# Slots' normalising in the scan moved from VectorE to ScalarE, and the second batch of tokens in the dispatch from POOL to ScalarE

### Which function is being tuned?

```python
def _L0_ffn_ref(x, norm_g, norm_b, slot_g, slot_b, scale, slot_embeds, Wg, bg, Wu, bu, Wd, bd):
    x = _layernorm(x, norm_g, norm_b)
    se = _layernorm(slot_embeds, slot_g, slot_b) * scale          # 16 experts x 64 slots x 128
    logits = jnp.einsum('bnd,esd->bnes', x, se)
    dispatch = jax.nn.softmax(logits, axis=1)
    combine = jax.nn.softmax(logits.reshape(x.shape[0], x.shape[1], -1), axis=-1)
    slots = jnp.einsum('bnd,bnes->besd', x, dispatch)
    ...
    return jnp.einsum('bns,bso->bno', combine, eout)

x = x + _L0_attn_a_ref(_layernorm(x, axis=-1), ...)               # the scan
x = x + _L0_ffn_ref(_layernorm(x, axis=-1), ...)
x = x + _L0_attn_b_ref(_layernorm(x, axis=-1), ...)
x = x + _L0_ffn_ref(_layernorm(x, axis=-1), ...)
```

### What was edited?

In the scan the four scalings of tile 1, the four of tile 2 and the fold matrix of tile 3 go from VectorE to ScalarE, between its `state_part` and its `x_tanh`. ScalarE computes scale * x + bias, so VectorE forms the bias -mean * scale once, in tile 0. In the dispatch ScalarE normalises the groups 4 to 7, after it has written the high parts of groups 0 to 3 and ahead of `row(0)`; POOL only splits. The lines that allot semaphores are left out below.

```diff
@@ -177,10 +177,8 @@
     def wait_normalised(self, eng, g):
         if g < 2:
             eng.wait_ge(self.by_dve, g + 1)
-        elif g < self.HALF:
+        else:
             eng.wait_ge(self.by_act, g - 1)
-        else:
-            eng.wait_ge(self.by_pool, g - self.HALF + 1)
 
     def normalise_on_vector(self, g):
         for n in range(self.G):
...
@@ -195,13 +193,6 @@
             last = self.nc.scalar.activation(self.xn[:, g, n, 1:DM], self.xf[:, t, 1:DM], ACT.Identity,
                                              scale=self.c.s[:, t:t + 1], bias=self.shift[:, t:t + 1])
         last.then_inc(self.by_act, 1)
-
-    def normalise_on_gpsimd(self, g):
-        for n in range(self.G):
-            t = g * self.G + n
-            last = self.nc.gpsimd.tensor_scalar(self.xn[:, g, n, 1:DM], self.xf[:, t, 1:DM], self.c.mean[:, t:t + 1],
-                                                self.c.s[:, t:t + 1], ALU.subtract, ALU.mult)
-        last.then_inc(self.by_pool, 1)
 
     def split_on_gpsimd(self, pool, g):
         tiles = slice(g * self.G, (g + 1) * self.G)
...
@@ -1008,6 +999,8 @@
                 tokens.normalise_on_scalar(g)
             for g in range(tokens.HALF):
                 tokens.high(act, g, LB[g])
+            for g in range(tokens.HALF, tokens.NG):
+                tokens.normalise_on_scalar(g)
             row(0)
             for n in range(STEPS):
                 p, u = n // TILES, n % TILES
...
@@ -1045,9 +1038,7 @@
 
             chain(pool, tokens.zero, nc.gpsimd.memset(tokens.xn[:, :, :, 0:1], UNIT), 1)
             nc.gpsimd.memset(eo[:, :, :, 2 * DM:2 * DM + 1], 1.0).then_inc(ones_ready, 1)
-            pool.wait_ge(tokens.rows.scales_ready, 1)
             for g in range(tokens.HALF):
-                tokens.normalise_on_gpsimd(tokens.HALF + g)
                 tokens.split_on_gpsimd(pool, g)
             nc.gpsimd.tensor_copy(id16[:, :], c.ident[:, :]).then_inc(id16_ready, 1)
             early = {2: 4, 5: 5, 8: 6, 11: 7}
...
@@ -1450,7 +1441,7 @@
         se_mean, se_scale, se32 = sb("se_mean", [P, SB]), sb("se_scale", [P, SB]), sb("se32", [P, NS])
         W = sb("W", [P, P])
         se_step, se_var, se_root, se_scaled = sem("se_step"), sem("se_var"), sem("se_root"), sem("se_scaled")
-        cols_scaled, w_step, w_ready = sem("cols_scaled"), sem("w_step"), sem("w_ready")
+        se_rows, cols_scaled, w_step, w_ready = sem("se_rows"), sem("cols_scaled"), sem("w_step"), sem("w_ready")
         se_turned, se32_ready, fold_turned, folded = sem("se_turned"), sem("se32_ready"), sem("fold_turned"), sem("folded")
         fold_copied, seh_ready, sel_ready, copied = sem("fold_copied"), sem("seh_ready"), sem("sel_ready"), sem("copied")
         SE = [ZB.ap().rearrange("p n b t -> p (n b t)"), XB.ap().rearrange("p n b t -> p (n b t)")]
...
@@ -1701,9 +1692,30 @@
                 nc.scalar.activation(se_sd[:, :, :], se_v[:, :, :], ACT.Sqrt).then_inc(se_root, 1)
                 nc.scalar.activation(c.spare[:, :], c.ones[:, 0:1], ACT.Tanh)
 
+            def slots_normalise(blocks):
+
+                def work():
+                    act.wait_ge(se_rows, 1)
+                    for j in blocks:
+                        last = nc.scalar.activation(se_nat[:, j, :], se_nat[:, j, :], ACT.Identity,
+                                                    scale=se_scale[:, j:j + 1], bias=se_mean[:, j:j + 1])
+                    last.then_inc(se_scaled, 1)
+                return work
+
+            def fold_matrix():
+
+                nc.scalar.activation(cols[:, 4:6], cols[:, 1:3], ACT.Copy, scale=cols[:, 3:4]).then_inc(cols_scaled, 1)
+                chain(act, w_step, nc.scalar.activation(W[:, :], c.ident[:, :], ACT.Copy, scale=c.gcol[:, 0:1]), 1)
+                chain(act, w_step, nc.scalar.activation(W[0:1, 1:P], c.gcol[0:1, 0:1].broadcast_to([1, P - 1]), ACT.Copy,
+                                                        scale=-1.0), 2)
+                nc.scalar.activation(W[:, 0:1], c.bcol[:, 0:1], ACT.Copy, scale=1.0 / UNIT).then_inc(w_ready, 1)
+
+            first, second = range(0, SB // 2), range(SB // 2, SB)
             act.wait_ge(const.cols_in, const.COLS)
             act.wait_ge(zeroed, 2)
-            periods(act, ((x_copy, 1), (first_tap, 1), (bc_copy, 1), (z_tanh, 1), (state_part, 0), (x_tanh, 1),
+            periods(act, ((x_copy, 1), (first_tap, 1), (bc_copy, 1), (z_tanh, 1), (state_part, 0),
+                          (once(1, slots_normalise(first)), 0), (once(2, slots_normalise(second)), 0),
+                          (once(3, fold_matrix), 0), (x_tanh, 1),
                           (decay_exp, 1), (b_copy, 1), (high_weights, 1), (once(0, slots_root), 1),
                           (once(K - 1, fold_evict), 0), (scale_x, 0), (once(K - 2, slots_evict), 0)), K)
 
...
@@ -1894,23 +1906,8 @@
                 dve.wait_ge(se_root, 1)
                 chain(dve, se_step, inverse_root(nc, dve, se_v[:, :, :], se_sd[:, :, :], se_y[:, :, :], se_t[:, :, :],
                                                  [(se_scale[:, :], 0)], se_step, 4), 8)
-
-            def slots_normalise(blocks):
-
-                def work():
-                    for j in blocks:
-                        last = nc.vector.tensor_scalar(se_nat[:, j, :], se_nat[:, j, :], se_mean[:, j:j + 1],
-                                                       se_scale[:, j:j + 1], ALU.subtract, ALU.mult)
-                    last.then_inc(se_scaled, 1)
-                return work
-
-            def fold_matrix():
-
-                nc.vector.tensor_scalar(cols[:, 4:6], cols[:, 1:3], cols[:, 3:4], None, ALU.mult).then_inc(cols_scaled, 1)
-                chain(dve, w_step, nc.vector.tensor_scalar(W[:, :], c.ident[:, :], c.gcol[:, 0:1], None, ALU.mult), 1)
-                chain(dve, w_step, nc.vector.tensor_scalar(W[0:1, 1:P], c.ones[0:1, 1:P], c.gcol[0:1, 0:1], -1.0,
-                                                           ALU.mult, ALU.mult), 2)
-                nc.vector.tensor_scalar(W[:, 0:1], c.bcol[:, 0:1], 1.0 / UNIT, None, ALU.mult).then_inc(w_ready, 1)
+                nc.vector.scalar_tensor_tensor(out=se_mean[:, :], in0=se_mean[:, :], scalar=-1.0, in1=se_scale[:, :],
+                                               op0=ALU.mult, op1=ALU.mult).then_inc(se_rows, 1)
 
             def slots_low():
                 for h in range(2):
...
@@ -1922,9 +1919,7 @@
 
             slot_scales()
             dve.wait_ge(zeroed, 2)
-            first, second = range(0, SB // 2), range(SB // 2, SB)
-            periods(dve, ((weighted_x, 0), (once(1, slots_normalise(first)), 0), (once(2, slots_normalise(second)), 0),
-                          (once(3, fold_matrix), 0), (residual, -1), (taps, 1), (z_gate, 1), (x_gate, 1),
+            periods(dve, ((weighted_x, 0), (residual, -1), (taps, 1), (z_gate, 1), (x_gate, 1),
                           (once(K - 1, slots_low), 0), (add_up, 0), (causal, 1), (once(0, slots_inverse), 1),
                           (update, 0), (skip, 0), (stats, -1)), K)
 
```

More of the change, by code:

```diff
@@ L165, in __init__ @@
         self.shift = ctx.enter_context(nc.sbuf_tensor(f"{name}_shift", [P, NT], F32))
-        self.shift_ready, self.zero, self.by_dve, self.by_act, self.by_pool = (
-            nc.alloc_semaphore(f"{name}_{what}") for what in ("shift_ready", "zero", "xn_by_dve", "xn_by_act", "xn_by_pool"))
+        self.shift_ready, self.zero, self.by_dve, self.by_act = (
+            nc.alloc_semaphore(f"{name}_{what}") for what in ("shift_ready", "zero", "xn_by_dve", "xn_by_act"))
         self.xh_hi, self.xh_ready, self.transposed, self.xT_hi, self.xT_ready = (
```

### What does the profiler show before the change?

The page is one execution under the profiler, slowest core; times in us unless marked ns, Lnnn a source line. Parts: engine busy times, 40 slices in busy tenths (PEclk is TensorE's granted clock), DMA queues, the critical chain, the costliest instruction groups (busy, mean ns, idle before and its releaser), DMA issues. The chain is left out here.

```text
span 904.0 us, 18096 instructions
## 1 busy us (share of the span) xinstructions
PE 833.1 (92%) x5945; PEld 542.9 (60%) x5945; DVE 654.8 (72%) x1557; ACT 606.0 (67%) x1328; POOL 446.9 (49%) x375
## 2 busy tenths in 40 slices
PE   6688899999789999989999999998789999989998
PEld 6567777777444444756666666665344444756665
DVE  5677877777666665678885599999766665678774
ACT  3675677776457767888887555543357767888887
POOL 3265788887762212322222589988662212322222
PEclk8797999999999999999999999999899999999999
DMA  6100111110000000000000000000000000000001
GB/s 154 36 18 18 36 35 35 50 37 18 1 1 1 1 1 0 2 1 2 2 1 1 1 2 0 0 0 1 0 1 1 1 1 1 2 2 25 24 19 31
DMA packets 22239, 12.78 MB, mean 14 GB/s; under 512 B 3300, under 2 KB 22168, under 8 KB 22168
## 3 DMA queue, kind: packets, MB, share of 16 engines
q1 hardware_dynamic: 17608, 10.28, 4.1%
q10 hardware_dynamic: 4560, 1.58, 0.8%
HBM read 9.76 MB, written 2.10 MB: 13 GB/s over the span
## 5 line engine op out<-in xcount | busy, mean ns | idle before, releaser
L630 POOL TENSOR_TENSOR moe_el<-moe_e,moe_eh 128x512 f16<-128x512 f32 x42 | 48.6, 1156 | 158.4 <-ACT moe_e L614 158.4
L1043 POOL TENSOR_TENSOR moe_el<-moe_e,moe_eh 128x512 f16<-128x512 f32 x42 | 48.5, 1155 | 154.6 <-ACT moe_e L988 154.6
L897 DVE TENSOR_REDUCE moe_mx<-moe_M 128x1 f32<-128x512 f32 x128 | 82.8, 684 | 35.3 <-PE moe_M L758 35.3
L611 ACT ACTIVATE moe_eh<-moe_L,sc 128x512 f16<-128x512 f32 x128 | 87.9, 687 | 26.9 <-PE moe_L L491 25.8
L985 ACT ACTIVATE moe_eh<-moe_L 128x512 f16<-128x512 f32 x128 | 76.3, 596 | 33.6 <-PE moe_L L748 33.6
L558 DVE TENSOR_REDUCE moe_comb_mx<-moe_M 128x1 f32<-128x512 f32 x112 | 75.5, 682 | 13.9 <-PE moe_M L466 13.9
L915 DVE TENSOR_TENSOR moe_el<-moe_L,moe_eh 128x512 f16<-128x512 f32 x86 | 58.2, 682 | 30.8 <-ACT moe_L L991 30.8
L2057 PE MATMUL att_CUM<-att_kv,upto 128*128 128x360 f32 (+1 forms) x192 | 78.3, 503 | 1.8 <-POOL att_kv L2143 0.7
L546 DVE TENSOR_TENSOR moe_el<-moe_L,moe_eh 128x512 f16<-128x512 f32 x86 | 59.0, 686 | 28.5 <-ACT moe_L L618 28.3
L2143 POOL TENSOR_TENSOR att_kv<-att_qk,att_vx 128x1152 f32<-128x1152 f32 x32 | 69.5, 2173 | 19.4 <-DVE att_qk L2170 17.3
L618 ACT ACTIVATE moe_L<-moe_L,sc 128x512 f32<-128x512 f32 x86 | 56.9, 662 | 2.8
(11 more groups left out here) (373 smaller groups left out, 2590.3 us busy)
## 6 DMA issues: line engine op xcount, KB each, us to landing
ssm_ew<-in_Wg SPq DMA_DIRECT2D x16, 128.0 KB, 2.1
ssm_ew<-in_Wu SPq DMA_DIRECT2D x16, 128.0 KB, 2.2
ssm_ew<-in_Wd SPq DMA_DIRECT2D x16, 128.0 KB, 2.2
out<-x_res SPq DMA_DIRECT2D x16, 128.0 KB, 1.8
x_res<-in_x_dram ACTq DMA_DIRECT2D x4, 256.0 KB, 6.6
x_res<-in_x_dram SPq DMA_DIRECT2D x4, 256.0 KB, 5.9
se_nat<-in_slot_embeds ACTq DMA_DIRECT2D x1, 512.0 KB, 11.7
front_wp_nat<-in_in_proj_w SPq DMA_DIRECT2D x1, 384.0 KB, 9.4
```

The source lines that it names most:

```text
L611: nc.scalar.activation(self.eh[:, r, :], bank[:, :], ACT.Exp, bias=c.sc[:, k:k + 1]).then_inc(self.exp_hi, 1)
L897: last = nc.vector.tensor_reduce(mx[:, j, c4:c4 + 1], MB[i % 2][:, :], AX.X, ALU.max).then_inc(maxed, 1)
```

### What were the times without the change?

| | |
|---|---|
| time, median of 3 runs | 906.06 us (905.29 to 906.51) |
| profiled execution: its time, its span | 905.69 us, 904.0 us |
| busy over the span | PE 833.1 (92%), DVE 654.8 (72%), ACT 606.0 (67%), POOL 446.9 (49%) |
| scan from 60 to 93 us, granted TensorE clock in its three windows of 11 us | 0.84, 0.96, 0.73 |
| scan from 104 to 214 us, granted TensorE clock | 1.00 |
| first dispatch: POOL's sixteen scalings and four splits | 233.8 to 254.3 us |
| first dispatch: the first transposes of the second batch on PE | 253.31 us |

### What happened to the run time?

The edit saved 0.55% of the run time.

The changed kernel took 901.99 us (899.23 to 976.07, 6 runs) against 906.01 us before on the same chips (905.29 to 907.83, 6 runs): a ratio of 0.9945, with a 95% interval of 0.9927 to 0.9963. One run, the 976.07 us, was disturbed and the ratio leaves it out; the median of the other five is 901.34 us. The forecast of 896.2 us with a range up to 899.5 us had the sign right and twice the size. The profiled execution took 901.34 us.

What follows compares the result with a forecast made beforehand. The prediction took VectorE's order ahead of the taps to set the end of three scan tiles. It summed 906.06 - 10.6 saved + 0.7 given back to 896.2 us, between 893.8 and 899.5.

Steps and rivals of the forecast that it cites:

- VectorE's slot work sets the tile time in three tiles of the scan, and its removal gives back the excess of 10.6 us: Scan, three slot tiles: VectorE's scalings and fold matrix delay the taps; moving them saves 2.24 + 4.17 + 4.16 = 10.6 us.
- ScalarE takes the four scalings in the 1.69 us that it idles: Scan, two tiles: four scalings cost ScalarE about 1.7 us, just what it idles in an even tile.
- The 0.4 us set aside for a delay: Scan, the first tile above all: about 0.4 us given back for delays that stick out.
- the 0.3 us for the clock: TensorE, 71 to 93 us: granted clock should hold once the stalls are gone; 0.3 us left for a rest.
- ScalarE's 16 scalings fit ahead of the logit row: Two dispatches: 16 scalings, some 6.4 us, go ahead of the logit row, where ScalarE idles 10.20 us for TensorE.
- POOL gets free earlier, and this is worth zero: Dispatches: POOL gets free earlier, but nothing waited long for it, so zero gain.

Runs made afterwards that it cites:

- the scan half alone: Against the kernel before, only the change's edits in `ssm_scan`, the dispatch left as before with POOL's helper for the scalings: 896.78 us, ratio 0.9904.
- the dispatch half alone: Against the kernel before, only the change's edits in the dispatch, the scan left as before: 910.54 us, ratio 1.0049.

### Why the prediction had the sign right and the size wrong

The main cause: the scan gained what was forecast, and the dispatch half, priced at zero, cost half of it, because POOL, rid of its scalings, split tokens while VectorE was still scaling, and slowed it. With the scan half alone the kernel took 896.8 us, with the dispatch half alone 910.5 us, and before 905.9 us: -9.1 and +4.6, which add up to -4.5; both together measured a ratio of 0.9945, about 5 us. With both and POOL's splits held back it took 896.5 us.

**VectorE's slot work sets the tile time in three tiles of the scan, and its removal gives back the excess of 10.6 us: right.** The three steps from tanh to tanh went from 12.67, 14.60 and 14.59 us to 10.30, 10.30 and 10.31.

**ScalarE takes the four scalings in the 1.69 us that it idles: right.** They took 1.69 us and the tanh followed at once; behind the fold matrix ScalarE still idled 0.49 us, against 1.65 in the next tile. The 0.4 us set aside for a delay and the 0.3 us for the clock were not needed: the granted clock in the windows of 11 us from 60 to 93 us is 1.00, where it was 0.84, 0.96 and 0.73 before.

**ScalarE's 16 scalings fit ahead of the logit row: right.** They took 6.25 us, and ScalarE still idled 5.37 us before it wrote the row, against 10.20 us before.

**POOL gets free earlier, and this is worth zero: wrong, the failing step.** The prediction asked only who had waited for POOL, and not what POOL would now run beside. Without its own scalings POOL begins to split group 0 as soon as VectorE has finished it, while VectorE is at group 1. One scaling of 0.34 us then takes 1.31 us and another 0.63, TensorE's transposes of group 1 start 1.25 us later after the stage's table load in each dispatch (6.19 us instead of 4.94), and TensorE's clock falls to half in both. From the table load to the logit row the first dispatch takes 21.14 instead of 18.22 us and the second 20.41 instead of 18.24. With POOL's splits held back until VectorE was through with both groups, the scalings took 2.13 us for eight again and the kernel 896.5 us, level with the 896.8 us of the scan half alone. This shows the cause: by the medians the move of the normalising to ScalarE costs nothing, and the overlap that it opened costs the 5 us. The traces bear most of it out: of the 5.1 us that the two dispatches of the changed kernel lost, 3.9 came back, and the 1.1 us left are a stretch at half clock in the first.

The rows of the kernel before held the sign of it. In the scan VectorE's scalings of 128 x 128 took 0.71 to 1.93 us, and on the timelines each of the eight ends within 0.1 us behind a two-operand operation of POOL. Two of them, with POOL's operations beside them:

```profile
61.70 1.68 DVE L1902 TENSOR_SCALAR se_nat<-se_nat,ssm_se_mean,ssm_se_scale 128x128 f32<-128x128 f32 x1
...
78.06 1.93 DVE L1902 TENSOR_SCALAR se_nat<-se_nat,ssm_se_mean,ssm_se_scale 128x128 f32<-128x128 f32 x1
...
61.64 1.66 POOL L1756 TENSOR_TENSOR ewl<-ssm_ew,ewh 128x768 f16<-128x768 f32 x1
...
78.02 1.90 POOL L1718 TENSOR_TENSOR ssm_am<-upto,ssm_a 128x1024 f32<-128x1024 f32 x1
```

The first pair ends at 63.38 and 63.30 us, the second at 79.99 and 79.92. The prediction used these durations as a price that falls away and did not ask why they were two to nearly six times the 0.34 us of the like scaling in the dispatch. The Trainium skill, SBUF — State Buffer, section "Who interferes with whom", states that an operation of VectorE in a mode with two ports and one of GpSimd take a shared pair of ports in turn, so that the later one blocks for the whole of the other. The pairs above and the 1.31 us beside the subtraction of 1.15 us agree. Which of the two had begun first they do not settle: POOL's record begins 0.06 and 0.04 us ahead of VectorE's in the pairs, and 0.08 us behind it at the 1.31 us. What the kernel before shows in its dispatch does not agree: there VectorE's scalings ran beside POOL's scalings and took 0.34 us each, 2.15 us for eight. The measurement decides, for this shape: what slowed VectorE here were POOL's cast and its two-operand operations, not its scaling. POOL was slowed a little instead: its first scaling, beside VectorE's, took 1.03 us and a later one, with VectorE all but through, 0.81.

```profile
233.78 1.03 POOL L202 TENSOR_SCALAR moe_tok_xn<-x_res,mean,s 128x127 f32<-128x127 f32 x1 [2.29 <-DVE s L104]
...
235.85 0.81 POOL L202 TENSOR_SCALAR moe_tok_xn<-x_res,mean,s 128x127 f32<-128x127 f32 x1
```

**The clock: not foreseen in the dispatch, and only half explained.** Six kernels were profiled: before, changed, each half alone, the changed one with POOL's splits held back, and the changed one with six idle products on TensorE in its wait. Of the 5.1 us given back, the later start of the transposes of group 1 (1.25 us in each dispatch) and the stretches at half clock share. The kernel with the idle products measures the two apart in the second dispatch: with the same late start and the clock held, the dispatch took 19.13 us to its row, 0.9 more than the 18.24 before, and the fall of the clock makes the other 1.3 of the changed kernel's 20.41.

There the clock, back at full speed, fell again in the changed kernel, where TensorE waited 1.57 us for group 1, and with the dispatch half alone, where the same wait stands, and in none of the four others: of these, three waited at most 0.33 us and one had its wait partly filled with the idle products. In the first dispatch it fell in four of six kernels, and a longer wait does not explain it. In the changed kernel the clock was down from about 224.9 us, ahead of the wait of 1.39 us that ended at 226.84. The kernel with the splits held back waited 2.04 and 0.30 us, just as the kernel before and the one with the scan half alone (2.03 and 0.32 to 0.33), and its clock fell, which cost 1.1 us, while theirs did not. What decides it stays open. One execution of each kernel was traced, and executions of one kernel differ: the four with the scan half alone took 895.6 and 895.9 us at a mean granted clock of 0.988 and 0.987, and 897.6 and 897.9 us at 0.978 and 0.980. So the fall in the first dispatch may belong to the execution as much as to the kernel.

**The attention was left out of the sum.** It took 141.14 us in the profile of the kernel before and 141.78 to 142.50 us in the five other kernels, none of which changes a line of it. The loss has two parts. The four kernels with the changed scan fall behind little by little at full clock, by 0.63 to 0.67 us in the first 120 us of the stage, and the dispatch half alone by 0.05. The rest, 0.01 to 0.75 us, comes in the last 10 us, where the clock falls to half, and it is the larger the earlier the clock falls: 3.2, 4.0, 4.8, 5.9 and 7.0 us ahead of the next stage go with 0.01, 0.04, 0.32, 0.69 and 0.75 us (in the kernel before it falls from about 634 us, 3.8 us ahead). With the scan half alone this can be up to 1.4 of the 1.8 us between 895.0 us, which the saving of 10.9 us in the scan would give, and the 896.8 us measured. The cause of either part was not tried.

### What carries over to other kernels?

When work is taken off POOL, ask what POOL will run earlier and which of VectorE's operations then stand beside it, before pricing the relief at zero. A VectorE operation with a duration that varies several-fold for one shape, as the 0.71 to 1.93 us here, can be a wait in disguise: lay POOL's timeline beside it. Here one wait on a semaphore, which delays splits whose result TensorE takes up some 20 us later, turned a gain of about 5 us into one of 9.5.

### What did the runs show of the hardware that was not expected?

- A VectorE scaling of 128 x 127 in f32, 0.34 us, took 1.31 us beside POOL's subtraction of 128 x 512, 0.63 us beside its cast of 128 x 512 and 0.34 us beside POOL's scalings of 128 x 127.
- After the same idle time of TensorE, 2.03 to 2.04 us at the same point of the program in the first dispatch, the granted clock stayed at 1.00 in the kernel before and with the scan half alone, and fell to 0.50 within 1 us of the end of the idle time with the splits held back, where TensorE's wait behind it (0.30 us) was no longer. One execution of each was traced.
